# A GAT layer and an attention layer on 128 graphs: the first two groups and the last pairs of a software pipeline get an instruction order of their own

### What does this kernel compute?

```python
def gat(feats, adj):
    fp = feats @ fc_w.T + fc_b
    q, k = fp @ q_w.T + q_b, fp @ k_w.T + k_b
    masked = q + swapaxes(k, 2, 1) + (1.0 - adj) * -1e9
    masked = where(masked >= 0, masked, 0.01 * masked)
    return softmax(masked, -1) @ fp + feats

def attention(x, adj):                       # 8 heads of 32
    q, k, v = heads(x @ Wq.T + bq), heads(x @ Wk.T + bk), heads(x @ Wv.T + bv)
    logits = q @ k.T / sqrt(32) + log(clip(adj, 1e-8))[:, None]
    out = merge(softmax(logits, -1) @ v) @ Wo.T + bo
    return layer_norm(x + out, gamma, beta)

return attention(gat(x, adj), adj)
```

### Which lines change?

The two iterations ahead of the loop are replaced on each engine by a sequence written out by hand. The loads come in another order: group 0's x stands ahead of `fcw_in`, group 1's x ahead of the first adjacency, and `qkb` has a semaphore of its own. PE projects group 0, broadcasts its k, and projects group 1 before it transposes group 0's attention; `LEADING_USES` gives the bank order for this. ACT and DVE put the splits of the weights between the steps of the first layer. The halves of x and the projections `fp` have two buffers each, by the parity of the group. For the last group, two of the four masks of each pair go to DVE (`mask_last`), the output of the last group's first pair and that of group 30's second pair go to an `f_ps` bank (`y_bank`), and the last pair's gamma, beta and store are done by graph, the first graph on POOL and the second on DVE. Other waits (the split of `fcw_lo` in two parts, the semaphores) follow from that. The loop itself has the same instructions.

```diff
     [("K1", 0), ("Q0", 0), ("V0", 0), ("V1", 0), ("AG1", 1), ("fp1", 2), ("fp3", 2)],
     [("K0", 0), ("Q1", 0), ("ET", 1), ("AG0", 1), ("fp0", 2), ("fp2", 2), ("kb", 2)],
 ]
+LEADING_USES = [
+    [("fp1", 0), ("fp3", 0), ("fp1", 1), ("fp3", 1), ("AG1", 0)],
+    [("fp0", 0), ("fp2", 0), ("kb", 0), ("fp0", 1), ("fp2", 1), ("ET", 0), ("AG0", 0), ("kb", 1)],
+]
...
-        xT_parts = halves_of("xT", C, G, N)
+        xT_parts = [halves_of("xT0", C, G, N), halves_of("xT1", C, G, N)]
         adj_in, adjT_in = sb("adj_in", G, N), sb("adjT_in", G, N)
         mask, adj_clip = sb("mask", G, N), sb("adj_clip", G, N)
-        fp = sb("fp", G, D + 2)
+        fp = [sb("fp0", G, D + 2), sb("fp1", G, D + 2)]
...
             return nc.Fori(start, end, engines=type(mybir.ALL_ENGINES)([eng.engine]), hint_back_edge=True)
 
+        def is_last(k):
+
+            return k.known and k.n == T - 1
+
+        def y_bank(k, p):
+
+            if is_last(k) and p == 0:
+                return f_ps[0]
+            if k.known and k.n == T - 2 and p == 1:
+                return f_ps[1]
+            return a_ps
+
         def nth(k, p):
 
...
+            (cols[:, :, :], vectors),
             (fcw_nat[:, :, :], fc_w.rearrange("(c p) n -> p c n", p=P)),
-            (cols[:, :, :], vectors),
-            (fcw_in[:, :, 0:D], fc_wT.rearrange("(c p) n -> p c n", p=P)),
-            (qkb[:, :], qk_b.partition_broadcast(P)),
         ]
         WEIGHTS = [
...
+                if is_last(k) and p == PAIRS - 1:
+                    for s in range(S):
+                        sp.wait_ge(last_out[s], 1)
+                        sp.dma_start(out_g[k.n, p][:, s], out_sb[p][:, s, :]).then_inc(out_stored[p], 16)
+                    return
                 sp.wait_ge(out_ready, nth(k, p) + 1)
                 sp.dma_start(out_g[k.n, p], out_sb[p][:, :, :]).then_inc(out_stored[p], 16)
 
...
+            sp.dma_start(fcw_in[:, :, :], fc_wT.rearrange("(c p) n -> p c n", p=P)).then_inc(fcw_loaded, 16)
+            load_xT(Group(0, 1))
             load_adj(Group(0, 0))
+            sp.dma_start(qkb[:, :], qk_b.partition_broadcast(P), allow_slow_non_contiguous=True).then_inc(qkb_loaded, 16)
             for dst, src in WEIGHTS:
                 sp.dma_start(dst, src).then_inc(weights_loaded, 16)
-            iteration(Group(-1, 0))
-            iteration(Group(-1, 1))
+            load_adjT(Group(0, 0))
+            load_adj(Group(0, 1))
+            load_adj(Group(0, 2))
+            load_xT(Group(0, 2))
             iteration(Group(0, 0))
             iteration(Group(0, 1))
             with loop(sp, 1, T // 2 - 2) as b:
                 iteration(Group(b, 0))
...
-                at_least(pe, scaled_ready, m)
+                if is_last(k):
+                    pe.wait_ge(OT_ready, m)
+                else:
+                    at_least(pe, scaled_ready, m)
                 if k.known and m == 0:
-                    pe.wait_ge(fold_copied, 4)
+                    pe.wait_ge(logit_bias_ready, 1)
+                    pe.wait_ge(fold_copied, 3)
...
 
+                y_ps = y_bank(k, p)
+                if is_last(k) and p == 0:
+                    pe.wait_ge(drained["V1"], T)
+                elif is_last(k):
+                    pe.wait_ge(OT_ready, PAIRS * T)
+                elif k.known and k.n == T - 2 and p == 1:
+                    pe.wait_ge(drained["Q1"], T)
...
+            pe.wait_ge(fcw_split, 2)
+            pe.wait_ge(consts_ready, 1)
+            for g in range(G):
+                project_x(Group(0, 0), g)
+            broadcast_k(Group(0, 0))
+            for g in range(G):
+                project_x(Group(0, 1), g)
+            fold_value_bias()
+            transpose_atten(Group(0, 0))
+            aggregate(Group(0, 0), 0)
+            aggregate(Group(0, 0), 1)
+            broadcast_k(Group(0, 1))
+            over_slots(pe, iteration)
 
         @block.scalar
...
+            def upper_first(dst, src, c):
+                return fn(dst[0][:, c, :, :], src[:, c, :, :], ACT.Copy)
+
+            def upper_weights(names):
                 for n, w in enumerate((wq, wk, wv, wo)):
-                    fn(w[0][:, :, :], w_in[:, n, :, :], ACT.Copy, scale=SCALE if n == 0 else 1.0).then_inc(weights_hi, 1)
-                act.wait_ge(weights_hi, 1)
+                    if n in names:
+                        fn(w[0][:, :, :], w_in[:, n, :, :], ACT.Copy, scale=SCALE if n == 0 else 1.0).then_inc(weights_hi, 1)
 
             nc.scalar.preload_act_table_set("natural_log_exp_and_others")
-            act.wait_ge(fold_copied, 1)
-            fn(fcw[0][:, :, :], fcw_in[:, :, :], ACT.Copy).then_inc(fcw_hi_ready, 1)
-            over_slots(act, iteration, split_weights)
+            act.wait_ge(xT_loaded[0], 16)
+            upper_first(xT_parts[0], xT_in[0], 0).then_inc(first_hi, 1)
+            upper_first(xT_parts[0], xT_in[0], 1).then_inc(xT_hi_ready, 1)
+            act.wait_ge(fcw_loaded, 16)
+            fn(fcw[0][:, :, 0:D], fcw_in[:, :, :], ACT.Copy).then_inc(fcw_hi_ready, 1)
+            copy_fp(Group(0, 0), 0)
+            copy_fp(Group(0, 0), 1)
+            upper_xT(Group(0, 1))
+            copy_fp(Group(0, 0), 2)
+            copy_fp(Group(0, 0), 3)
+            act.wait_ge(weights_loaded, 16 * len(WEIGHTS))
+            fn(bq_scaled[:, :], bq_col[:, :, 0], ACT.Copy, scale=SCALE).then_inc(weights_hi, 1)
+            upper_weights((0, 1))
+            copy_fp(Group(0, 1), 0)
+            copy_fp(Group(0, 1), 1)
+            upper_weights((2,))
+            copy_fp(Group(0, 1), 2)
+            upper_weights((3,))
+            copy_fp(Group(0, 1), 3)
+            for g in range(G):
+                exp_first_layer(Group(0, 0), g)
+            copy_attenT(Group(0, 0))
+            act.wait_ge(drained["AG0"], 1)
+            upper_first(x1T_parts, x1T[0], 0).then_inc(first_hi, 1)
+            act.wait_ge(drained["AG1"], 1)
+            upper_first(x1T_parts, x1T[0], 1).then_inc(x1T_hi_ready, 1)
+            act.wait_ge(weights_hi, 1)
+            act.wait_ge(fold_copied, 3)
+            for c in range(C):
+                add_out_bias(Group(0, 0), c)
+            over_slots(act, iteration)
 
         @block.vector
         def _(dve):
...
+                if r == 1:
+                    dve.wait_ge(clip_ready, T)
+                dve.wait_ge(exp_ready, R * (PAIRS * (T - 1) + p) + r + 1)
+                v.tensor_tensor(probs[:, r, :, :, :], probs[:, r, :, :, :],
+                                adj_clip[:, S * p:S * (p + 1), :].unsqueeze(2).to_broadcast([P, S, C, N]),
+                                ALU.mult).then_inc(probs_ready, 1)
+
             def mean_variance(k, p):
...
+                if is_last(k) and p == PAIRS - 1:
+                    for s in range(S):
+                        v.tensor_scalar(scaled[:, s, :], a_ps[:, s * D:(s + 1) * D], mean_var[:, s, 0:1],
+                                        rstd[:, s:s + 1], ALU.subtract, ALU.mult).then_inc(last_scaled, 1)
+                    dve.wait_ge(last_scaled, S)
+                    dve.wait_ge(out_ready, m)
+                    v.tensor_tensor(out_gamma[:, 1, :], scaled[:, 1, :], gamma_row[:, :], ALU.mult).then_inc(last_gamma, 1)
+                    dve.wait_ge(last_gamma, 1)
+                    dve.wait_ge(out_stored[p], 16 * (T - 1))
+                    v.tensor_tensor(out_sb[p][:, 1, :], out_gamma[:, 1, :], beta_row[:, :], ALU.add).then_inc(last_out[1], 1)
+                    return
                 for s in range(S):
-                    last = v.tensor_scalar(scaled[:, s, :], a_ps[:, s * D:(s + 1) * D], mean_var[:, s, 0:1],
+                    last = v.tensor_scalar(scaled[:, s, :], y_bank(k, p)[:, s * D:(s + 1) * D], mean_var[:, s, 0:1],
                                            rstd[:, s:s + 1], ALU.subtract, ALU.mult)
                 last.then_inc(scaled_ready, 1)
 
...
+                    mask_last(1, 1)
+                    mask_last(1, 3)
                 if (t + 1).exists():
...
+                        mask_last(0, 1)
                     mean_variance(t + -1, 1)
+                if is_last(t):
+                    mask_last(0, 3)
+                    scale_rows(t + -1, 1)
                 if t.exists():
                     row_max(t, 1, 0)
...
+                if (t + -1).exists() and not is_last(t):
                     scale_rows(t + -1, 1)
...
+            def lower_first(dst, src, hi_ready):
+                dve.wait_ge(hi_ready, 1)
+                v.tensor_tensor(dst[1][:, 1, :, :], src[:, 1, :, :], dst[0][:, 1, :, :].bitcast(F32),
+                                ALU.subtract).then_inc(first_lo, 1)
+
+            def lower_weights(n, w):
+                if n == 0:
+                    dve.wait_ge(weights_hi, 5)
+                v.scalar_tensor_tensor(w[1][:, :, :], w_in[:, n, :, :], SCALE if n == 0 else 1.0,
+                                       w[0][:, :, :].bitcast(F32), ALU.mult, ALU.subtract).then_inc(weights_split, 1)
+
```

(130 more changed lines are left out.)

9 lines of the change are left out of this document (removed).

### Where does the old version spend its time?

The page is one execution under the profiler, slowest core; times in us unless marked ns, Lnnn a source line. Parts: engine busy times, 40 slices in busy tenths (PEclk is TensorE's granted clock), DMA queues, the critical chain, the costliest instruction groups (busy, mean ns, idle before and its releaser), DMA issues.

```text
span 968.6 us, 32566 instructions
## 1 busy us (share of the span) xinstructions
PE 914.8 (94%) x13396; PEld 813.5 (84%) x13396; DVE 686.5 (71%) x1324; ACT 614.4 (63%) x1383; POOL 698.7 (72%) x552
## 2 busy tenths in 40 slices
PE   3699999999999999999999999999999999999883
PEld 3578888888898888889888888988888888888773
DVE  1357777777777877877787787777778777877642
ACT  2466766666676666666666666666666767666442
POOL 1256877877787777787777778777777877777664
PEclk9799999999999999999999999999999999999898
DMA  5111021211101111211111210111121021211101
GB/s 152 33 45 40 29 67 65 65 54 65 46 30 65 65 59 60 65 34 42 65 65 54 65 64 24 53 65 65 54 65 62 14 65 65 65 54 33 35 23 35
DMA packets 33275, 52.57 MB, mean 54 GB/s; under 512 B 2912, under 2 KB 20832, under 8 KB 33248
## 3 DMA queue, kind: packets, MB, share of 16 engines
q1 hardware_dynamic: 33248, 52.19, 16.8%
HBM read 35.40 MB, written 16.78 MB: 54 GB/s over the span
## 4 chain that ended last, share of the span: by engine, by line
PE 91%; DVE 2%; issue 2%; POOL 2%; ACT 1%; DMA 0%; POOLq 0%; SPq 0%; DVEq 0%; ACTq 0%
PE f_ps L288 39%; PE a_ps L419 9%; PE s_ps L364 7%; PE s_ps L383 7%; PE o_ps L400 7%; PE f_ps L331 6%; PE a_ps L403 6%; PE a_ps L413 3%; PE s_ps L380 3%; PE f_ps L322 2%; PE f_ps L315 2%; PE s_ps L370 1%; POOL probs L842 1%; DVE neg_max L698 1%; DVE OT_lo L717 1%
## 5 line engine op out<-in xcount | busy, mean ns | idle before, releaser
L842 POOL TENSOR_TENSOR probs<-probs,adj_clip 128x512 f32<-128x512 f32 x256 | 339.1, 1356 | 179.1 <-ACT probs L552 179.1
L698 DVE TENSOR_REDUCE neg_max<-s_ps 128x4 f32<-128x512 f32 x256 | 160.7, 680 | 24.6 <-PE s_ps L364 24.6
L552 ACT ACTIVATE probs<-s_ps 128x512 f32<-128x512 f32 x256 | 135.5, 603 | 41.0 <-PE s_ps L383 41.0
L400 PE MATMUL o_ps<-probs,V 128*32 128x128 f32 x2048 | 105.6, 278 | 8.2 <-DVE scaled L738 5.7
L691 DVE SCALAR_TENSOR_TENSOR x1T<-f_ps,cols,xT_in 128x512 f32<-128x512 f32 x64 | 47.7, 745 | 84.6 <-PE f_ps L331 84.6
L403 PE MATMUL a_ps<-probs,ones 128*32 128x128 f32 x2048 | 104.2, 275 | 0.0
L725 DVE BATCH_NORM_STATS2 stats<-a_ps 128x6 f32<-128x256 f32 x128 | 48.5, 420 | 66.0 <-PE a_ps L419 66.0
L849 POOL TENSOR_TENSOR out_gamma<-scaled,rows 128x512 f32<-128x512 f32 x64 | 82.2, 1284 | 16.9 <-DVE scaled L738 7.8
L822 POOL TENSOR_TENSOR xT_lo<-xT_in,xT_hi 128x512 fp32r<-128x512 f32 x64 | 85.5, 1356 | 9.9 <-ACT xT_hi L499 9.9
L383 PE MATMUL s_ps<-QT,KT 32*128 32x128 f32 x2048 | 92.5, 294 | 0.0
L717 DVE TENSOR_TENSOR OT_lo<-OT,OT_hi 128x512 fp32r<-128x512 f32 x64 | 69.0, 1078 | 27.2 <-ACT OT_hi L529 26.0
(11 more groups left out here) (101 smaller groups left out, 2696.7 us busy)
## 6 DMA issues: line engine op xcount, KB each, us to landing
xT_in<-in_xT SPq DMA_DIRECT2D x32, 512.0 KB, 4.4
out<-out_sb SPq DMA_DIRECT2D x64, 256.0 KB, 2.2
adj_in<-in_adj SPq DMA_DIRECT2D x32, 256.0 KB, 2.9
adjT_in<-in_adjT SPq DMA_DIRECT2D x32, 256.0 KB, 2.7
w_in<-in_wT SPq DMA_DIRECT2D x1, 1024.0 KB, 8.1
fcw_nat<-in_fc_w SPq DMA_DIRECT2D x1, 256.0 KB, 2.6
fcw_in<-in_fc_wT SPq DMA_DIRECT2D x1, 256.0 KB, 3.0
rows<-in_row_vectors SPq DMA_DIRECT2D x1, 256.0 KB, 9.1
```

What stands on the lines that cost most here:

```text
L400: mm(o_ps[r * DK:(r + 1) * DK, n], V[:, S * p + s, f0:f0 + DK], probs[:, r, s, o, :], start=True, stop=True)
L552: fn(probs[:, r, :, :, :], s_ps[r][:, :], ACT.Exp).then_inc(exp_ready, 1)
L698: v.tensor_reduce(neg_max[:, r, :], s_ps[r][:, :].rearrange("p (j n) -> p j n", j=S * C), AX_X, ALU.max, negate=True).then_inc(max_ready, 1)
L842: g_.tensor_tensor(probs[:, r, :, :, :], probs[:, r, :, :, :], adj_clip[:, S * p:S * (p + 1), :].unsqueeze(2).to_broadcast([P, S, C, N]), ...
```

### How long did it take before?

| | before |
|---|---|
| median time | 970.97 us |
| time of the profiled execution | 970.38 us |
| its span | 968.6 us |
| PE busy | 914.8 us (94%) |
| POOL busy | 698.7 us (72%) |
| DVE busy | 686.5 us (71%) |
| ACT busy | 614.4 us (63%) |
| granted PE clock, mean | 0.983 of full speed |

### What did the forecast say?

The prediction took PE to bound the kernel in the loop, with gains only where PE waits at start and end. It summed 970.97 - 13 (start) - 8 (end) = 950 us, range 944 to 957.

### What happened to the run time?

New time over old: 0.9866, so faster.

The changed kernel takes 959.91 us (957.93 to 960.22, 4 runs) against 971.07 us (970.92 to 974.68) for the kernel before: a ratio of 0.9866, with a 95% interval of 0.9837 to 0.9894.

A forecast was written before the change was run, and what follows sets the result against it.

The forecast's parts named there:

- a stall at `scaled`: End: PE waits for `scaled` before attending the last group's second last pair; removing it gives 3 us, plus 1 to 2 by clock.
- The start: 13 us forecast: Before the loop: three savings put group 0's attention layer at about 30 us in place of 42.93, 13 us gained.
- The first projection would start 4 to 5 us earlier: Start: group 0's projection no longer waits for the 4.25 us `qkb` transfer, and x is split in halves on two engines.
- The weight splits move behind the logits: Start: splits of the weights, which stood ahead of the logits, move behind them; no separate size given.
- Group 1 is projected inside the wait for `atten`: Start: group 1's projection fills the 9.9 us wait for `atten` instead of coming behind it; no separate size given.
- the counter effect: Start: first layer's exponentials now stand behind group 1's copies and three of the weight copies; no size given.
- the forecast's 30: Start: attention layer of group 0, its weight projections, forecast at about 30 us in place of 42.93.
- The clock: Start: PE, which still idles there, may run at a reduced clock; no size given.
- The forecast's way to a slower kernel: Loop settles in another phase, PE waiting 0.8 us more in each of 30 iterations: 24 us back, 974 us; slower chance 0.02.
- The end: 8 us forecast: After the loop: savings from `scaled`, clock, masks, gamma and beta, counted as 8 us since not all add up.
- Two masks on DVE would save about 2 us for each pair: End: two of four masks on DVE shorten the POOL mask rows of 2.50 and 2.48 us, about 2 us each.
- Gamma and beta halved, 1.3 us: End: the last gamma of 1.26 us and the beta behind it are halved, 1.3 us together.

### Why was the prediction wrong in size?

The direction was right, the size was not: 21 us were forecast and 11.2 measured. The main cause of the measured gain is the new start. With the new start and the old end the kernel took 963.36 us, 8.5 us less than the kernel before in the same set (971.84 us); the new end added about 3 us. Two steps failed above all: at the start the exponentials queued behind group 1's copies, a delay that was named and given no size (3.6 us), and at the end the forecast counted 4 to 5 us for a stall at `scaled` that the change doesn't touch.

**The start: 13 us forecast, 6.5 measured at the first scores.** The forecast took three parts.

- *The first projection would start 4 to 5 us earlier.* Right: 8.89 us in place of 13.81. The transfer of `qkb` is gone from its chain, and the low half of x on DVE takes 1.41 us there where both halves on POOL took 2.49; how the 4.9 us divide was not tested.
- *The weight splits move behind the logits.* Right: the logits came 8.7 us earlier, 3.8 us more than the projection ahead of them.
- *Group 1 is projected inside the wait for `atten`.* It was, but this is the step of the start that failed. The forecast named the counter effect, that the first layer's exponentials now stand behind group 1's copies, and put no number on it. The profile of the changed kernel has it. DVE's timeline (start us, duration us) gives the input of the exponentials:

```profile
17.89 0.69 DVE L759 SCALAR_TENSOR_TENSOR leaky<-logit 128x512 f32<-128x512 f32 x1
```

  and the chain of waits the exponentials themselves, behind the last copy:

```profile
21.93 0.38 ACT fp L560
22.31 1.54 ACT exp L567 x8
```

  `leaky` was ready at 18.6 us and the exponentials began at 22.31. From the start of the logits to that of the exponentials it took 6.4 us in place of 2.7, so 3.6 of the 8.7 us were given back. With the exponentials moved ahead of three of the four copies (and the reciprocal of their sums ahead of the weight splits on DVE), they began at 18.68 us, the weight projections at 29.88 us, which is the forecast's 30, the first scores came at 38.54 instead of 42.31 us, and the kernel took 955.47 instead of 959.91 us. With group 1's projection put back where it was, and the exponentials free, the kernel took 957.84 us, against 958.50 us for the changed kernel beside it: filling the wait brought nothing as long as it delayed the chain waited for. Of the 3.6 us, 1.3 went with the execution: in a second trace of the changed kernel group 1 was projected at the full clock and the exponentials began at 21.02 us.
- *The point of comparison was wrong.* The forecast set 30 us against the 42.93 us of the chain's row, but PE had begun these weight projections earlier. PE's timeline of the kernel before (start us, duration us):

```profile
41.13 0.48 PE L288 MATMUL f_ps<-x1T_hi,wk_hi 128*128 128x512 f32 x1
```

  That oversized the gain by 1.8 us. In the changed kernel they begin at 33.56 us, 7.6 us earlier.
- *The clock.* The forecast allowed for a reduced clock and left it out of the sum. The weight projections and values took 8.75 us (33.56 to 42.31) against 7.66 before (41.13 to 48.79), since PE had waited 2.0 us for `x1T_lo` and ran the first ones at half clock: 1.1 us. By these steps, 12.9 (from 42.93 to 30) - 1.8 - 3.6 - 1.1 is 6.4 us, the measured start within 0.1. With group 1's projection just ahead of them the same products ran at the full clock and took 7.6 us (33.15 to 40.74). The windows of the changed kernel (the granted clock is the column after POOL):

```profile
34.00:36.00 2.00, 2.00 (x7) 1.56 (x6) 1.93 (x6) 0.09 (x1) 0.00 (x0) 0.56 0.32 121
36.00:38.00 2.00, 2.00 (x7) 1.52 (x7) 0.53 (x2) 0.60 (x1) 0.00 (x0) 0.59 0.00 0
```

**The loop: unchanged was forecast; it keeps the gain and adds 1.6 us.** The advance on the kernel before grows from 6.5 to 8.1 us over 29 groups, nearly evenly, by about 0.05 us a group. All seven traces with the two buffers show a growth of 1.2 to 1.6 us. The loop has the same instructions; why it is 0.2% shorter stays open. The forecast's way to a slower kernel, a loop in another phase, did not occur.

**The end: 8 us forecast, 2.4 by the traces and about 3 by the medians.**

- *The stall at `scaled` would go, with 3 us and 1 to 2 of clock.* Wrong, the stall was misread. In the kernel before it lies at 913.0 us, in the changed kernel at 905.03, with the same 2.9 us. It is the attention product of group 30's first pair, which waits for the output of group 29's second; the change frees only the products of group 31. Of those, the second pair's had waited 2.85 us for `scaled` in the kernel before, until 951.68 us, but the masks ended at 951.51 us, nearly as late. Nor was the stall of group 30 worth 3 us: with that wait removed too, the kernel took 959.19 us, 0.7 less, since the masks and then DVE's `shifts` end at nearly the same time. At this stall the changed kernel's trace still gained 1.3 us, from its start to the scores behind it (5.03 us in place of 6.32), because the clock came back sooner. That goes with the execution and not with the new end: with the new start and the old end this stretch took 4.96 us, and with the new end but all masks on POOL 6.32.
- *Two masks on DVE would save about 2 us for each pair.* Too large. Pair 0's masks gained 1.4 us. But the row maxima for pair 1 are DVE work too, and they queue behind its masks (`neg_max` at 931.17 us), PE waits 1.7 us for the `shifts` behind them and the clock falls (0.50 of full speed from 936 to 938 us, where the kernel before has 1.00 at the same scores). The advance on the kernel before went from 9.4 to 10.9 us at pair 0's masks, back to 10.1 at pair 1's product and to 9.4 at the last `stats`: in this pair of traces nothing was left of it by then. Against the changed kernel with all masks on POOL, 962.36 us, they do show a gain: of its 2.9 us more in span 1.3 arose from the clock ahead of the masks and 0.7 from the clock in the product behind them, so the masks on DVE were worth 0.9 to 1.6 us by the traces and 2.4 by the medians, and not 4.
- *Gamma and beta halved, 1.3 us.* Right: 1.1 us between the last `stats` and the end.

The sum is 6.5 + 1.6 + 2.4 = 10.5 us, the difference of the two spans. Of the 2.4, the 1.3 us of clock are luck; how the roughly 3 us that the times show for the new end divide between its instructions and the clock stays open.

### What carries over to other kernels?

Work moved into another engine's wait is not free if its consumers (copies, splits) stand in an in-order queue ahead of the chain that is waited for: read when that chain's input is ready (`leaky` at 18.6 us) and when its next instruction starts (22.3 us), and put the short urgent work first. Before a stall is counted as gained, name the group and pair on both sides of the wait and check that the change touches that one, and then look for the second and third chain that end beside it. At the ends of a pipeline an offload to the less busy engine is worth less if urgent work stands behind it there (here 0.9 to 2.4 us where 4 were counted).

### What did the runs show of the hardware?

- **The granted clock differs between executions of one kernel.** Two executions of the changed kernel projected group 1 at 0.22 and 0.12 us a product from nearly the same start (17.20 and 17.32 us); the windows below are 18 to 20 us of each, at 0.50 and 1.00 of 2.4 GHz (the granted clock is the column after POOL). The first scores differed by 1.4 us. Where the last group's first pair follows its masks on POOL, the same 64 matmuls took 1.99 us in the kernel before and 3.65 with the old end behind the new start. The runs of one kernel spread by 1.3 to 5.0 us, so differences of 1 us had to be read from the traces. The Trainium skill's page "TensorE: Matmul & The Clock Gate" (section "What's actually happening") says that the number of matmuls at the low clock at a kernel's start varies from run to run of one kernel. The two traces agree with that, at 18 us (0.50 against 1.00).

```profile
18.00:20.00 2.00, 2.00 (x11) 2.00 (x11) 0.91 (x2) 0.39 (x1) 0.00 (x0) 0.50 0.01 3
```

  The second execution:

```profile
18.00:20.00 2.00, 2.00 (x19) 2.00 (x18) 1.03 (x3) 1.34 (x4) 0.00 (x0) 1.00 0.00 0
```

- **DVE and POOL slow each other.** Two masks on DVE took 3.07 us (938.39 to 941.46) while POOL ran two in 2.95 us from 937.94, that is 1.5 us each on either; on POOL alone four took 4.96 us, 1.24 each, and one on DVE that began just before POOL's masks ended took 0.73 us (929.50), with POOL's next instruction slowed from 1.28 to 1.74 us. So the four that ran side by side needed 3.52 us (937.94 to 941.46), not far from the 3.9 us of two of each in turn. DVE's `OT_lo` took 0.69 us with POOL idle (936.62 us) and 1.03 us with POOL busy (946.28 us). The Trainium skill's page "SBUF — State Buffer" (section "SBUF: two separate sides") says that a DVE instruction with both inputs in SBUF and a GpSimd instruction that reads SBUF take turns at a shared port pair, one blocked for the whole of the other; 3.52 us beside 3.9 in turn agrees with that roughly.
